# Second layer of a two-layer transformer kernel: the passage from attention to the feed-forward part handed over tile by tile

## What was changed

The halves of `xres` are signalled apart (`xres_made`), and ScalarE squares the first while VectorE squares the second. The last product of the inverse root is folded into the scaling of the rows, which are signalled half by half. Each feature tile has a bank of its own (0, 1, 6, 7) and its own signals through copy, subtraction and the first gate matmuls. Gate products go to banks 4 and 5 and up products to 6 and 7, each with its own signal. For the last head the output weights are cast before the last values are copied. The exponential of the token gate moves into the attention loop, and a square root whose result is overwritten later is added there.

```diff
+        COLUMN_BANK = [0, 1, 6, 7]
...
-            def rows_to_columns(src, bank):
+            def normed_columns():
                 for sb in range(NSB):
+                    pe.wait_ge(normed, sb + 1)
                     for k in range(KD):
-                        mm = nc.tensor.transpose(PS[:, bank + k // 2, (k % 2) * SEL + sb * P:(k % 2) * SEL + (sb + 1) * P],
-                                                 src[:, sb, k * P:(k + 1) * P], ident[:, :])
-                mm.then_inc(ht_done, 1)
+                        mm = nc.tensor.transpose(PS[:, COLUMN_BANK[k], sb * P:(sb + 1) * P],
+                                                 hsel_normed[:, sb, k * P:(k + 1) * P], ident[:, :])
+                        if sb == NSB - 1:
+                            mm.then_inc(ht_done, 1)
...
-                mm.then_inc(wo2_done, 1)
+                    if sb or h == NHQ - 1:
+                        mm.then_inc(wo2_done, 1)
...
-            pe.wait_ge(normed, 1)
-            rows_to_columns(hsel_normed, 4)
-            pe.wait_ge(ht_copied, 3 * KD)
-            pe.wait_ge(h2_lo, KD)
+            normed_columns()
...
                 for q in range(2):
                     n = 0
                     for k in range(KD):
+                        if isinstance(f, int) and f == 0 and q == 0:
+                            pe.wait_ge(ht_copied, 2 * KD + k + 1)
+                            pe.wait_ge(h2_lo, k + 1)
                         for a, b in PASSES:
-                            mm = nc.tensor.matmul(PS[:, 4 + u, q * SEL:(q + 1) * SEL], gus[a][:, u, q * KD + k, :],
+                            mm = nc.tensor.matmul(PS[:, 4 + 2 * q + u, 0:SEL], gus[a][:, u, q * KD + k, :],
                                                   h2s[b][:, k, :], start=(n == 0), stop=(n == 3 * KD - 1))
                             n += 1
-                mm.then_inc(g2_done, 1)
+                    mm.then_inc((gate2_done, g2_done)[q], 1)
...
+            def square_of_result():
+                act.wait_ge(xres_made, 1)
+                nc.scalar.activation(hsel_normed[:, 0, :], xres[:, 0, :], ACT.Square,
+                                     accum_out=stat[:, 7, 0:1]).then_inc(squared, 1)
...
             def copy_result():
-                act.wait_ge(ht_done, NSB + 1)
                 for k in range(KD):
-                    nc.scalar.activation(h2s[0][:, k, :], PS[:, 4 + k // 2, (k % 2) * SEL:(k % 2 + 1) * SEL], ACT.Copy,
+                    act.wait_ge(ht_done, NSB + k + 1)
+                    nc.scalar.activation(h2s[0][:, k, :], PS[:, COLUMN_BANK[k], 0:SEL], ACT.Copy,
                                          scale=ln_sb[:, 1, k:k + 1]).then_inc(ht_copied, 1)
...
+            def copy_last_out():
+                h = NHQ - 1
+                act.wait_ge(wo2_done, h - 1)
+                nc.scalar.copy(wos[0][:, h % 2, :], wo_sb[:, h, :]).then_inc(wo2_hi, 1)
+                act.wait_ge(pv2_done, h + 1)
+                nc.scalar.copy(outs[0][:, h % 2, :], PS[:, 5, 0:SEL]).then_inc(out2_hi, 1)
...
-            copy_out(NHQ - 1)
-            act.wait_ge(gate_seq, 2)
-            nc.scalar.activation(stat[:, 6, :], stat[:, 5, :], ACT.Exp, scale=-1.0).then_inc(gate_exp, 1)
+                if g == NG2 - 3:
+                    act.wait_ge(gate_seq, 2)
+                    nc.scalar.activation(stat[:, 6, :], stat[:, 5, :], ACT.Exp, scale=-1.0).then_inc(gate_exp, 1)
+                elif g == NG2 - 2:
+                    nc.scalar.activation(stat[:, 1, :], stat[:, 0, :], ACT.Sqrt)
+            copy_last_out()
...
+                if not (isinstance(f, int) and f < 2):
+                    act.wait_ge(g2_done, f - 1)
                 nc.scalar.copy(gus[0][:, u, KD:2 * KD, :], wu_sb[:, :, cols]).then_inc(gu_hi, 1)
...
             down_high(0, 0)
+            square_of_result()
             root_of_result()
...
-                act.wait_ge(g2_done, f + 1)
+                act.wait_ge(gate2_done, f + 1)
...
-                for sb in range(NSB):
-                    step(nc.vector.tensor_tensor_reduce(scratch[:, :], src[:, sb, :], src[:, sb, :], 1.0, 0.0,
-                                                        ALU.mult, ALU.add, stat[:, 7, sb:sb + 1]))
+                dve.wait_ge(xres_made, 2)
+                step(nc.vector.tensor_tensor_reduce(scratch[:, :], xres[:, 1, :], xres[:, 1, :], 1.0, 0.0,
+                                                    ALU.mult, ALU.add, stat[:, 7, 1:2]))
+                dve.wait_ge(squared, 1)
...
-                step(nc.vector.tensor_tensor(stat[:, 4, :], stat[:, 2, :], stat[:, 3, :], ALU.mult))
...
+            def last_out_low():
+                h = NHQ - 1
+                dve.wait_ge(wo2_hi, h + 1)
+                nc.vector.tensor_tensor(wos[1][:, h % 2, :], wo_sb[:, h, :], wos[0][:, h % 2, :].bitcast(F32),
+                                        ALU.subtract).then_inc(wo2_lo, 1)
+                dve.wait_ge(out2_hi, h + 1)
+                nc.vector.tensor_tensor(outs[1][:, h % 2, :], PS[:, 5, 0:SEL], outs[0][:, h % 2, :].bitcast(F32),
+                                        ALU.subtract).then_inc(out2_lo, 1)
...
             gate_up_low(0, 0)
+            dve.wait_ge(ht_done, NSB)
             for sb in range(NSB):
-                dve.wait_ge(wo2_done, NHQ)
-                dve.wait_ge(ht_done, NSB)
-                nc.vector.tensor_tensor(xres[:, sb, :], PS[:, 6 + sb, :], hsel[:, sb, :], ALU.add).then_inc(gate_seq, 1)
-            dve.wait_ge(gate_seq, 6)
-            inverse_rms(xres)
+                dve.wait_ge(wo2_done, NHQ + sb)
+                nc.vector.tensor_tensor(xres[:, sb, :], PS[:, 6 + sb, :], hsel[:, sb, :], ALU.add).then_inc(xres_made, 1)
+            inverse_rms()
             for sb in range(NSB):
-                ins = nc.vector.tensor_scalar(hsel_normed[:, sb, :], xres[:, sb, :], stat[:, 4, sb:sb + 1], None, ALU.mult)
-            ins.then_inc(normed, 1)
-            gate_up_low(1, 1)
-            down_low(0, 0)
-
+                nc.vector.tensor_scalar(hsel_normed[:, sb, :], xres[:, sb, :], stat[:, 2, sb:sb + 1], stat[:, 3, sb:sb + 1],
+                                        ALU.mult, ALU.mult).then_inc(normed, 1)
+            gate_low(1, 1)
             for k in range(KD):
-                dve.wait_ge(ht_copied, 2 * KD + 2 * (k // 2) + 2)
-                nc.vector.scalar_tensor_tensor(h2s[1][:, k, :], PS[:, 4 + k // 2, (k % 2) * SEL:(k % 2 + 1) * SEL],
+                dve.wait_ge(ht_copied, 2 * KD + k + 1)
+                nc.vector.scalar_tensor_tensor(h2s[1][:, k, :], PS[:, COLUMN_BANK[k], 0:SEL],
                                                ln_sb[:, 1, k:k + 1], h2s[0][:, k, :].bitcast(F32),
                                                ALU.mult, ALU.subtract).then_inc(h2_lo, 1)
+            up_low(1, 1)
+            down_low(0, 0)
...
                 dve.wait_ge(silu2, f + 1)
+                dve.wait_ge(g2_done, f + 1)
...
-                nc.vector.tensor_tensor(inner[:, u, :], sg1[:, u, :], PS[:, 4 + u, SEL:2 * SEL], ALU.mult).then_inc(mul2, 1)
+                nc.vector.tensor_tensor(inner[:, u, :], sg1[:, u, :], PS[:, 6 + u, 0:SEL], ALU.mult).then_inc(mul2, 1)
```

More of the change, by code:

```diff
@@ L383, in adaln_ffn_kernel @@
         h2_lo = sem("h2_lo")
+        xres_made = sem("xres_made")
+        squared = sem("squared")
+        gate2_done = sem("gate2_done")
         gu_hi = sem("gu_hi")
@@ L1373, in _ @@
                 linear_tiles(c)
+            def square_of_result():
+                act.wait_ge(xres_made, 1)
+                nc.scalar.activation(hsel_normed[:, 0, :], xres[:, 0, :], ACT.Square,
+                                     accum_out=stat[:, 7, 0:1]).then_inc(squared, 1)
             def root_of_result():
-                act.wait_ge(norm, 3)
+                act.wait_ge(norm, 2)
                 nc.scalar.activation(stat[:, 1, :], stat[:, 0, :], ACT.Sqrt).then_inc(root, 1)
             def copy_result():
-                act.wait_ge(ht_done, NSB + 1)
                 for k in range(KD):
-                    nc.scalar.activation(h2s[0][:, k, :], PS[:, 4 + k // 2, (k % 2) * SEL:(k % 2 + 1) * SEL], ACT.Copy,
+                    act.wait_ge(ht_done, NSB + k + 1)
+                    nc.scalar.activation(h2s[0][:, k, :], PS[:, COLUMN_BANK[k], 0:SEL], ACT.Copy,
                                          scale=ln_sb[:, 1, k:k + 1]).then_inc(ht_copied, 1)
@@ L1877, in _, with inverse_rms @@
                 linear_tiles(c)
-            def inverse_rms(src):
+            def inverse_rms():
                 seen = [0]
@@ L1992, in _ @@
                 out_low(HG * g)
-            out_low(NHQ - 1)
+            last_out_low()
             dve.wait_ge(gate_exp, 1)
@@ L1999, in _, with gate_low @@
             dve.wait_ge(gate_seq, 4)
-            def gate_up_low(f, u):
+            def gate_low(f, u):
                 cols = slice(f * P, (f + 1) * P) if isinstance(f, int) else bass.ds(f * P, P)
@@ L2006, in gate_up_low, with up_low @@
```

(36 more changed lines are left out.)

## What the kernel has to compute

```python
attn_out = einsum('hst,thd->shd', att, v).reshape(S, 2048) @ wo     # S = 256, D = 512
x1 = x + attn_out
h2 = x1 * rsqrt(mean(x1 * x1, axis=-1) + EPS) * ln2_w
mlp = silu(h2 @ w_gate) * (h2 @ w_up) @ w_down                      # inner width 2048
processed = x1 + mlp
gate = sigmoid(sel_scores).reshape(S, 1)
gated = gate * processed + (1.0 - gate) * x
output = hidden_states.at[b, idx].set(gated)
```

## Where the time went without the edit

| | |
|---|---|
| time, median of 3 runs | 890.12 us (889.6 to 890.48) |
| profiled execution: its own time, its span | 891.64 us, 889.5 us |
| mean granted TensorE clock | 0.991 |
| busy over the span: TensorE, VectorE, ScalarE | 852.6 us (96%), 669.3 us (75%), 374.5 us (42%) |
| two gate and up blocks at the start of the feed-forward part, 48 matmuls | from 811.66 us |
| ScalarE's four copies of the turned rows, behind the last transpose | 1.58 us |
| TensorE's wait right ahead of the first down block, in the chain | 0.51 us |
| gate and up block in the steady loop, 24 matmuls | 2.87 us |
| down block in the steady loop, 6 matmuls | 1.39 us |

### Its profile

The page is one execution under the profiler, slowest core; times in us unless marked ns, Lnnn a source line. Parts: engine busy times, 40 slices in busy tenths (PEclk is TensorE's granted clock), DMA queues, the critical chain, the costliest instruction groups (busy, mean ns, idle before and its releaser), DMA issues.

```text
span 889.5 us, 13641 instructions
## 1 busy us (share of the span) xinstructions
PE 852.6 (96%) x5384; PEld 715.1 (80%) x5384; DVE 669.3 (75%) x828; ACT 374.5 (42%) x826; POOL 8.5 (1%) x14
## 2 busy tenths in 40 slices
PE   7999999999999999989999999999999999996997
PEld 7899999998878788877888888888788445885996
DVE  5798897898898998788998884435454767866664
ACT  6776777768752312122121211221222013774553
POOL 1000000000000000000000000000000000000000
PEclk9999999999999999999999999999999999997999
DMA  7101201211533101010010101004636614530000
GB/s 276 42 25 66 67 25 43 67 43 48 184 128 144 35 0 36 1 35 18 18 36 9 47 0 60 1 0 175 238 119 228 257 71 180 246 111 32 1 0 24
DMA packets 26161, 69.78 MB, mean 78 GB/s; under 512 B 3200, under 2 KB 11776, under 8 KB 24064
## 3 DMA queue, kind: packets, MB, share of 16 engines
q1 hardware_dynamic: 25632, 67.53, 21.1%
q0 software_dynamic: 480, 1.57, 0.5%
HBM read 55.98 MB, written 13.11 MB: 78 GB/s over the span
## 4 chain that ended last, share of the span: by engine, by line
PE 76%; DVE 13%; ACT 6%; DMA 2%; issue 2%; POOL 0%; DVEq 0%; SPq 0%; ACTq 0%
PE PS L822 22%; PE PS L873 11%; PE PS L1114 5%; PE PS L1007 5%; PE PS L728 5%; PE PS L951 4%; PE PS L666 4%; ACT prob L1206 3%; PE PS L779 3%; PE PS L1126 2%; PE PS L1052 2%; PE PS L681 2%; PE PS L742 2%; PE PS L768 1%; DVE spare L1485 1%
## 5 line engine op out<-in xcount | busy, mean ns | idle before, releaser
L822 PE MATMUL PS<-ys,wtabA 128*128 (+1 forms) x576 | 135.4, 390 | 1.0 <-DVE hf L1701 1.0
L822 PEld LDWEIGHTS PS<-ys,wtabA 128*128 128x128 f32 x576 | 107.6, 188 | 24.4 <-issue 1.3
L1293 ACT ACTIVATE sg<-PS 128x512 f32<-128x512 f32 x42 | 25.1, 599 | 187.8 <-PE PS L822 187.8
L822 PE MATMUL PS<-ys,wtabB 128*128 (+1 forms) x384 | 89.7, 389 | 0.0
L822 PEld LDWEIGHTS PS<-ys,wtabB 128*128 128x128 f32 x384 | 72.1, 188 | 15.0
L666 PE MATMUL PS<-xs,w_sb 128*128 128x256 f32 x672 | 82.3, 284 | 0.3 <-DVE xs L1593 0.3
L666 PEld LDWEIGHTS PS<-xs,w_sb 128*128 128x128 f32 x672 | 80.9, 192 | 1.6 <-issue 1.6
L1206 ACT ACTIVATE prob<-prob,negmax 128x64 f32<-128x64 f32 x256 | 62.9, 337 | 8.7 <-DVE negmax L1629 8.7
L873 PE MATMUL PS<-hs,wtabA 128*128 128x512 f32 x272 | 66.5, 389 | 0.0
L1701 DVE TENSOR_TENSOR hf<-sg,PS 128x512 f32<-128x512 f32 x42 | 28.9, 688 | 43.9 <-PE PS L822 23.4
L873 PEld LDWEIGHTS PS<-hs,wtabA 128*128 128x128 f32 x272 | 51.1, 188 | 10.6
(11 more groups left out here) (222 smaller groups left out, 1449.1 us busy)
## 6 DMA issues: line engine op xcount, KB each, us to landing
idx_raw<-in_idx SPq DMA_DIRECT2D x22, 384.0 KB, 3.1
y_dram<-yc SPq DMA_DIRECT2D x8, 512.0 KB, 3.8
y_raw<-y_dram SPq DMA_DIRECT2D x4, 1024.0 KB, 8.3
h_dram<-h_tile SPq DMA_DIRECT2D x16, 256.0 KB, 2.0
out_rows<-out_tile SPq DMA_DIRECT2D x16, 256.0 KB, 2.0
wo_sb<-in_wo SPq DMA_DIRECT2D x1, 4096.0 KB, 13.3
wg_sb<-in_wgate SPq DMA_DIRECT2D x2, 2048.0 KB, 9.0
wu_sb<-in_wup SPq DMA_DIRECT2D x4, 1024.0 KB, 7.7
```

Of the source, the lines that this page charges most:

```text
L822: mm = nc.tensor.matmul(PS[:, 4 + 2 * (f % 2) + q, :], w[a][:, q * D + k * P:q * D + (k + 1) * P], ys[b][:, k, bass.ds(c * CF, CF)], start ...
```

## On the chip

Faster: a run takes 0.56% less time than it did.

The changed kernel took 886.15 us (median of 6 runs, 885.18 to 887.96), the kernel before 890.74 us beside it (6 runs, 889.60 to 892.43). The ratio is 0.9944, 95% interval 0.9933 to 0.9955: about 5.0 us less. The forecast was 884.9 us, range 882.5 to 886.6.

What follows compares the result with a forecast made beforehand. The prediction took TensorE to be starved by a serial chain between the last output projection and the first gate block. Terms of 4.3 us at TensorE's start and 0.8 us at down-block waits sum to 5.1 us: 884.9 us, range 882.5 to 886.6.

Steps and rivals of the forecast that it cites:

- The last head's order: Last output projection: casting its weights before the last values ends removes a 0.42 us wait; VectorE's work moves up about 0.5 us.
- One square on ScalarE: Ahead of the scaling: one of two 0.69 us squares leaves VectorE, as ScalarE squares the first half meanwhile; 0.7 us.
- The folded product: Inverse root ahead of the scaling: one small step goes, 0.2 us.
- Halves signalled apart: Scaling to transposes: transposes can start after half of the 0.89 us scaling; 0.4 us.
- Transposes, copies and subtractions overlapped: Ahead of the first gate matmul, which needs tile 0 alone: of 4.64 us about 2.1 remain, 2.5 us go.
- Sum at TensorE's start: Start of the first gate block: the terms up to there together bring 4.3 us.
- Gate signalled before up: Down blocks: SiLU runs under up matmuls; the first's 0.51 us wait and most of the last's 0.48 go, 0.8 us.
- The clock would still fall: TensorE's idle stretch: about 4 us, just short of the time until the earlier fall, yet the fall to 0.50 was expected.
- The value put on an upright clock: TensorE after its idle stretch: without the clock's fall some 2 us more are won.
- The early square root: Attention: the extra square root loads its table while ScalarE has slack; nothing charged.
- The rival: 14 steady blocks: ScalarE's up wait stalls TensorE 0.4 us each, 5.6 us, about 890.7 us; chances 0.02 slower, 0.04 within 0.2%.

## Looking back

### Why the forecast was right, and which of its terms were off

The main cause of the measured 5.0 us (ratio 0.9944, 0.9933 to 0.9955) is that TensorE starts the feed-forward part 4.01 us earlier: from the last values matmuls of attention to the first gate matmul it is 10.04 us after the change and 14.05 before. The largest piece is the handover from scaled rows to gate matmuls by halves and tiles. With that handover alone made whole again the kernel lost 2.6 us in timed runs (ratio 0.9973, 0.9963 to 0.9983) and its trace 2.02 us to the first gate matmul. With the chain ahead of the scaling put back alone the trace lost 1.47 us there; with gate and up products signalled together again, nothing there and 0.86 us in the waits ahead of the down blocks. Those two lost 1.4 and 1.3 us in timed runs, with intervals that overlap the changed kernel's (0.9946 to 0.9974 and 0.9943 to 0.9974), so the order of the three pieces rests on the traces.

The granted clock is not behind the gain. With extra matmuls that kept it up in both kernels, 4.60 us lay between them from the last values matmuls to the last down matmuls, against 4.55 us with the clock in play.

Point by point:

- **The last head's order was to move VectorE's work up by 0.5 us.** From the last values matmuls to VectorE's first low part of the gate weights it took 2.91 us (800.52 less 797.61) and takes 2.30 us (801.20 less 798.90): 0.61 us. The projections of the last two heads run without the 0.42 us wait.
- **One square on ScalarE, 0.7 us.** From the start of the residual additions (801.80 before, 802.48 after) to the first step behind the squares (804.59 and 804.53) it took 2.79 us and takes 2.05 us: 0.74 us. ScalarE's square starts at 803.20, behind the first half's addition, and had to be done by VectorE's own square's end; with its accumulator read it ended at 803.92, ahead of VectorE's at 804.49. Square and square root share one table load, made at 793.61 us in the attention loop, and none stands between them.
- **The folded product, 0.2 us.** The steps from there to the scaling took 1.50 us and take 1.30: 0.20 us.
- **Halves signalled apart, 0.4 us.** From the start of the scaling to the first transpose it took 0.93 us and takes 0.60: 0.33 us.
- **Transposes, copies and subtractions overlapped, 2.5 us; this term of the forecast's sum was too large.** From the first transpose to the first gate matmul it took 4.64 us and takes 2.51, so 2.13 us were won. The step that missed is the forecast that about 2.1 us would remain: at the low clock the five transposes that stand ahead of the first finished tile took 1.34 us, and each of the copy and the subtraction took its 0.48 and 0.49 us behind them. With the clock kept up by extra matmuls the five transposes took 0.80 us, and 1.95 us remained (807.92 less 805.97), so the 2.1 us would have fitted a full clock.
- **Sum at TensorE's start: 4.3 us forecast, 4.01 us measured.** With the last head's order, the squares and the folded product put back alone the kernel lost 1.4 us in timed runs and 1.47 us on the way to the first gate matmul.
- **Gate signalled before up, so that SiLU runs under the up matmuls, 0.8 us.** In the changed kernel the wait ahead of the first down block is gone and that ahead of the last fell from 0.48 to 0.13 us, 0.86 us in all. With gate and up signalled together again, 0.50 and 0.49 us were back. In the profiled pair the clock took 0.48 us back, since the first 48 matmuls took 8.48 us after and 8.00 before. A rule bears on why the banks had to part: the Trainium skill, "PSUM — Partial Sum Buffer", PSUM bank collisions raise a hardware error, says that the chip does not arbitrate when TensorE writes a bank which ScalarE or VectorE reads. By that rule SiLU could only start early with up in another bank. The trace has it so: SiLU of block 0 starts at 811.87 us, while the up matmuls run until ScalarE's next wait on them ends at 814.43; no run here shows a collision.
- **The clock would still fall; that came true by luck.** It fell for 10.24 us in both profiled kernels. The forecast set the new idle stretch of about 4 us just short of the time from idleness to the fall, some 4 us in the kernel before, and expected the fall nevertheless, without a reason. The stretch was 4.1 us, as forecast, but the fall came 2.1 us after the last projection (at 804.4, the projection ended at 802.3), against 4.3 us in the kernel before (806.0 and 801.7) and 5.3 us with the handover made whole (807.5 and 802.2). The value put on an upright clock, some 2 us, was about right: extra matmuls in the idle stretch took the changed kernel 2.3 us lower by the ratios, and 2.95 us in the trace. The Trainium skill, "TensorE: Matmul & The Clock Gate", Terms, puts the penalty at the throttled time times the share of the clock that is missing. By that rule the 5.68 us of low clock from the first gate matmul (808.94 to 814.62) would cost an estimated 2.8 us. The trace comes near it: the first 48 matmuls took 2.40 us more than in the kernel with extra matmuls.
- **The early square root costs nothing.** Its table load took 1.28 us and put off ScalarE's next copies, but from the projection ahead of it to the last values matmuls TensorE took 6.34 us (792.56 to 798.90), and the same stretch took 6.38 us before (791.23 to 797.61). The Trainium skill, "ScalarE: Activation LUTs", What ACT_TABLE_LOAD costs, gives 1283 ns for such a load, and the trace agrees. The same section of the Trainium skill adds a drain of about 1380 ns to each switch of tables; here the next activation follows right behind the load, at 794.90 us, so none shows.
- **The rival, that ScalarE's new wait for the up matmuls stalls TensorE by 0.4 us in each steady block, did not come.** Down block to down block it is 4.26 us before and after, with TensorE busy 26.00 of 26 us from 824 to 850 us in both.

Of the 1.25 us between forecast (884.9) and median (886.15) about half is the yardstick: the forecast took its gain from 890.12 us (3 runs), and beside the changed kernel the kernel before had a median of 890.74 over 6 runs (the forecast's own terms, 5.1 us off 890.12, give 885.0, and the rival's 5.6 us on top give 890.6 in place of the 890.7 stated). Another 0.3 us is the part of the overlap that did not come; what is left is smaller than the interval of the ratio.

### What to carry to other kernels

Where one engine starves behind a serial chain over several others, hand over in the units in which the consumer can begin, with a bank and a signal for each: here it was worth more than all shortening of the chain's own steps, 2.02 against 1.47 us in the traces. Size such an overlap at the clock which the starved engine has when it wakes, not at the one it had before it went idle. And when the traces of two executions are set side by side, count from an instruction that both have just ahead of the change, since a drift of 1.3 us upstream hid a quarter of this gain.

### What the runs showed of the hardware

The granted clock did not fall at a fixed time after TensorE went idle: 2.1, 4.3 and 5.3 us after the last projection in three kernels. The low stretch came in two lengths, 10.24 us in the kernel before and in the changed one, 6.83 us in the three kernels with a part undone. The transposes alone did not raise it; it rose 3.5 to 5.7 us after the first gate matmul. With it the first 48 matmuls took 7.50 to 8.48 us, a spread of 1 us, while their number and size were the same in all five traces. The kernel with the handover made whole, windows ahead of the fall and behind it:

```profile
802.00:807.50 5.50, 0.94 (x8) 0.70 (x7) 4.95 (x15) 1.58 (x5) 0.00 (x0) 1.00 0.28 116
807.70:814.20 6.50, 3.78 (x18) 3.41 (x17) 2.58 (x6) 3.25 (x7) 0.00 (x0) 0.50 0.00 0
```

TensorE worked 0.94 us of the first 5.5 and held the full clock through it.

Where the clock falls differs by execution, and not only by kernel. The code of the first layer is the same in all seven kernels, and near 390 us TensorE has an idle stretch there of 2.4 us. In the trace of the kernel before the clock fell 0.7 us after TensorE had resumed and stayed low for about 3.4 us; in the trace of the same kernel with extra matmuls in the second layer it did not fall. Timeline and windows, the kernel before and then the kernel before with extra matmuls:

```profile
392.32 4.05 PE L822 MATMUL PS<-ys,wtabC 128*128 x10 [2.35 <-DVE hf L1701]
...
393.20:396.20 3.00, 3.00 (x9) 2.35 (x8) 3.00 (x4) 0.00 (x0) 0.00 (x0) 0.50 0.00 0
```

```profile
392.44 3.93 PE L822 MATMUL PS<-ys,wtabC 128*128 x16 [2.37 <-DVE hf L1707]
...
393.20:396.20 3.00, 3.00 (x14) 2.44 (x13) 3.00 (x4) 0.00 (x0) 0.00 (x0) 1.00 0.00 0
```

The mean clock of that second execution is 0.999; the nine untraced ones of the same kernel have 0.996 or 0.997, and it took 887.16 us where they took 888.76 to 889.70. The changed kernel has means of 0.990 in two executions and 0.992 in four, the kernel with the handover whole 0.990 to 0.994. So the two lengths of the low stretch, with one trace for each kernel, cannot be put down to the kernels, and differences of up to 1 us between single traces behind the first gate matmul are no measure of a change. Where the fall came in the untraced executions is not known.
